# Strassen's scheme for the first feed-forward products of a transformer layer

## What was changed

The 54 chunks after the first ten are taken in 27 pairs. For each pair and each of the two weights, the product is seen as 2 x 2 blocks: two hidden chunks by two halves of the contraction (8 chunks of features each), times two halves of the contraction by two halves of the tokens. Seven products of eight matmuls each replace the 64 matmuls. The sums and differences of the inputs (T1, T6, T7 and two in place) are formed once; those of the weights, five for each pair and weight, on VectorE; ScalarE copies three partial results out of PSUM and VectorE combines them with what TensorE adds up after. Each of the last three products is added onto the earlier content of its bank.

The sums T1, T6, T7 and the weight sums lie in `lnx`, which held hidden chunks 16 to 31 before. Hidden chunks 0 to 15 are therefore written to device memory after their butterflies and read back to `lnx` after the last pair; hidden chunks 48 to 63 take their place in `att`. The products with W2 begin with chunks 16 to 47.

Also changed: the LayerNorm statistics of the two main token blocks are taken from sums of four feature chunks, formed on VectorE, by 16 matmuls instead of 64; ScalarE squares, and no longer casts, there.

```diff
--- before.py
+++ after.py
...
+NPAIR = (FCH - F0) // 2
+QUAD = [1, 2, 3, 6, 4, 5, 7]
+SUM_USED = [1, 2, 6]
...
             if c < 16:
                 return att[:, c * NTOK:(c + 1) * NTOK]
-            if c < 32:
-                return lnx[:, (c - 16) * NTOK:(c - 15) * NTOK]
-            return xhid[:, (c - 32) * NTOK:(c - 31) * NTOK]
+            if c < 48:
+                return xhid[:, (c - 16) * NTOK:(c - 15) * NTOK]
+            return att[:, (c - 48) * NTOK:(c - 47) * NTOK]
...
+        def xblock(c, s):
+            return {(0, 0): 0, (1, 1): 1, (0, 1): 2, (1, 0): 3}[c // 8, s]
+        def xf(c, s, n=1):
+            base = xblock(c, s) * HB + c % 8 * SUB
+            return xcv[:, base:base + n * SUB]
+        XB = [xcv[:, n * HB:(n + 1) * HB] for n in range(4)]
+        T1, T6, T7 = [lnx[:, n * HB:(n + 1) * HB] for n in range(3)]
+        WSUM = [lnx[:, 3 * HB + n * NTOK:3 * HB + (n + 1) * NTOK] for n in range(4)]
+        RHS = {1: T1, 2: XB[0], 3: XB[2], 4: XB[3], 5: XB[1], 6: T6, 7: T7}
+        sil4 = [[rb[:, :].bitcast(BF16)[:, (2 * j + s) * SUB:(2 * j + s + 1) * SUB] for s in range(2)] for j in range(2)]
+        M1 = [half(sc, 0), sv[:, :].bitcast(F32)]
+        M2 = half(sc, 1)
+        M3 = [rd[:, :], sk[:, :].bitcast(F32)]
+        QB = [dict(a=0, c=1, d=2, b=3), dict(a=4, c=5, d=6, b=7)]
...
+        for k in range(NPAIR):
+            for f in (F0 + 2 * k, F0 + 2 * k + 1):
+                L1[f, 0] = ring_load(d_w1[f], "sg", 7 * (k + 1))
+            for f in (F0 + 2 * k, F0 + 2 * k + 1):
+                L3[f, 0] = ring_load(d_w3[f], "sl", 7 * (k + 1))
...
+            def quad_stat(b, q):
+                if q == 0:
+                    E.wait_ge(S["amu"], b)
+                    E.wait_ge(S["vvar"], b)
+                E.wait_ge(S["vxs"], 4 * (b - 2) + q + 1)
+                E.matmul(bank(6), onesc[:, :], xsum(b, q), start=(q == 0), stop=(q == 3), skip_group_check=True)
+                E.wait_ge(S["vqs"], 4 * (b - 2) + q + 1)
+                E.matmul(bank(7), onesc[:, :], sqs(b, 4 * q), start=(q == 0), stop=(q == 3),
                          skip_group_check=True).then_inc(S["pst"], 1)
...
+            def pair_hadamard(k):
+                E.wait_ge(S["lp"], 4 * (k + 1))
+                for j in range(2):
+                    for s in range(2):
+                        E.matmul(bank(4 + 2 * j + s), h128_sb[:, :], sil4[j][s], start=True, stop=True).then_inc(S["fh"], 1)
+            def quad(k, v):
+                q = 2 * k + v
+                la, lb = quad_loads(q)
+                A, Bw = wbuf(la), wbuf(lb)
+                s1, s2, s5 = [WSUM[(3 * q + i) % 4] for i in range(3)]
+                lhs = {1: s1, 2: s2, 3: A[:, 0:1024], 4: Bw[:, 1024:2048], 5: s5, 6: Bw[:, 0:1024], 7: A[:, 1024:2048]}
+                out = {1: "a", 2: "d", 3: "c", 4: "d", 5: "c", 6: "b", 7: "a"}
+                for n, m in enumerate(QUAD):
+                    if m == 1:
+                        E.wait_ge(S["ws"], 5 * q + 1)
+                        if q == 0:
+                            E.wait_ge(S["tf"], 4)
+                            E.wait_ge(S["fsi"], 2 * F0 - 1)
+                        elif q == 1:
+                            E.wait_ge(S["amu"], 8)
+                            E.wait_ge(S["vvar"], 8)
+                            E.wait_ge(S["fhc"], 2 * F0)
+                        elif v:
+                            E.wait_ge(S["fhc"], 2 * F0 + 2 * k)
+                        else:
+                            E.wait_ge(S["gd"], 6 * (k - 1) + 4)
+                    elif m == 2:
+                        E.wait_ge(S["ws"], 5 * q + 2)
+                        if q == 0:
+                            E.wait_ge(S["vap"], 96)
+                        elif not v:
+                            E.wait_ge(S["gd"], 6 * (k - 1) + 5)
+                    elif m == 3:
+                        wait_w(E, la)
+                        if q == 0:
+                            hadamard(2 * F0 - 1)
+                            E.wait_ge(S["tf"], 16)
+                            E.wait_ge(S["fsi"], 2 * F0)
+                        elif not v:
+                            E.wait_ge(S["gd"], 6 * k)
+                    elif m == 6:
+                        E.wait_ge(S["ws"], 5 * q + 4)
+                    elif m == 4:
+                        wait_w(E, lb)
+                        E.wait_ge(S["lc" if v else "gc"], 3 * k + 2)
+                        if q == 0:
+                            E.wait_ge(S["tf"], 20)
+                    elif m == 5:
+                        E.wait_ge(S["lc" if v else "gc"], 3 * k + 3)
+                    else:
+                        E.wait_ge(S["ws"], 5 * q + 5)
+                    for c in range(8):
+                        mm = E.matmul(bank(QB[v][out[m]]), lhs[m][:, c * 128:(c + 1) * 128],
+                                      RHS[m][:, c * SUB:(c + 1) * SUB], start=(n < 4 and c == 0), stop=(c == 7),
+                                      skip_group_check=True)
+                    mm.then_inc(S["sl" if v else "sg"], 1)
+                    if m == 6 and k and not v:
+                        pair_hadamard(k - 1)
+            for k in range(NPAIR):
+                quad(k, 0)
...
+            E.wait_ge(S["gd"], 6 * NPAIR)
+            E.wait_ge(S["gs"], 4 * NPAIR)
+            E.wait_ge(S["bfv"], len(BF_LIST))
             for u in range(4):
+                unit(0, u, (1, 2), u == 0)
+                if u == 0:
+                    pair_hadamard(NPAIR - 1)
+            unit(1, 0, (1, 2), True)
+            unit(1, 1, (1, 2))
+            for u in range(4):
+                E.wait_ge(S[f"hr{u}"], 16)
+                unit(0, u, (0,))
+            unit(1, 2, (1, 2, 0))
...
+            def quad_sums(b, q):
+                n = 4 * (b - 2) + q
+                E.wait_ge(S[f"xm{b - 2}"], 16)
+                E.wait_ge(S["vap"], nap)
+                if n:
+                    E.wait_ge(S["vxs"], n)
+                E.tensor_tensor(two(rc[:, :]), pair(x_sb, 2 * q, b - 2), pair(x_sb, 2 * q + 1, b - 2), ALU.add
+                                ).then_inc(S["vxh"], 1)
+                E.wait_ge(S["vxh"], n + 1)
+                E.wait_ge(S["dv"], HEAD0 + 3)
+                E.tensor_tensor(xsum(b, q), half(rc, 0), half(rc, 1), ALU.add).then_inc(S["vxs"], 1)
+                E.wait_ge(S["asq"], 24 + 4 * n + 4)
+                w = xcv[:, 4 * q * SUB:(4 * q + 4) * SUB]
+                E.tensor_tensor(w[:, 0:NTOK], w[:, 0:NTOK], w[:, NTOK:2 * NTOK], ALU.add).then_inc(S["vqh"], 1)
+                E.wait_ge(S["vqh"], n + 1)
+                E.tensor_tensor(w[:, 0:SUB], w[:, 0:SUB], w[:, SUB:NTOK], ALU.add).then_inc(S["vqs"], 1)
...
+            def weight_sums(q):
+                la, lb = quad_loads(q)
+                wait_w(E, la)
+                wait_w(E, lb)
+                A, Bw = wbuf(la), wbuf(lb)
+                a11, a12, a21, a22 = A[:, 0:1024], A[:, 1024:2048], Bw[:, 0:1024], Bw[:, 1024:2048]
+                for i, (x, y) in enumerate([(a11, a22), (a21, a22), (a11, a12)]):
+                    n = 3 * q + i
+                    if n >= 4:
+                        p = (n - 4) // 3
+                        E.wait_ge(S["sl" if p % 2 else "sg"], 7 * (p // 2) + SUM_USED[(n - 4) % 3])
+                    E.tensor_tensor(WSUM[n % 4], x, y, ALU.add).then_inc(S["ws"], 1)
+                E.wait_ge(S["ws"], 5 * q + 3)
+                E.tensor_tensor(a21, a21, a11, ALU.subtract).then_inc(S["ws"], 1)
+                E.tensor_tensor(a12, a12, a22, ALU.subtract).then_inc(S["ws"], 1)
+            def quad_c22(k, v):
+                dn = S["ld" if v else "gd"]
+                E.wait_ge(S["lc" if v else "gc"], 3 * k + 3)
+                E.tensor_tensor(M3[v], M3[v], M2, ALU.subtract).then_inc(dn, 1)
+                E.wait_ge(dn, 6 * k + 1)
+                E.tensor_tensor(M1[v], M1[v], M3[v], ALU.add).then_inc(dn, 1)
+                E.wait_ge(dn, 6 * k + 2)
+                E.wait_ge(S["sl" if v else "sg"], 7 * k + 4)
+                E.tensor_tensor(M1[v], bank(QB[v]["b"]), M1[v], ALU.add).then_inc(dn, 1)
+            def quad_c11(k, v):
+                dn = S["ld" if v else "gd"]
+                E.wait_ge(S["sl" if v else "sg"], 7 * k + 7)
+                if not v:
+                    E.wait_ge(S["gs"], 4 * k + 2)
+                E.tensor_tensor(M3[v], bank(QB[v]["a"]), M3[v], ALU.add).then_inc(dn, 1)
+                E.wait_ge(dn, 6 * k + 4)
+                E.tensor_tensor(M3[v], bank(QB[v]["d"]), M3[v], ALU.add).then_inc(dn, 1)
+                E.wait_ge(dn, 6 * k + 5)
+                E.tensor_tensor(M3[v], M3[v], bank(QB[v]["c"]), ALU.subtract).then_inc(dn, 1)
+            def gated(j, s, lin):
+                E.tensor_tensor(sil4[j][s], sil4[j][s], lin, ALU.mult).then_inc(S["lp"], 1)
...
+            for k in range(NPAIR):
+                if k:
+                    quad_c11(k - 1, 1)
+                    E.wait_ge(S["ld"], 6 * k)
+                    gated(0, 0, M3[1])
```

(236 more changed lines are left out.)

87 lines of the change are left out of this document (35 added, 52 removed).

## The program it belongs to

```python
def _L0_ffn_ref(x, W1, W2, W3):
    up_gate = jnp.einsum('bsd,hd->bsh', x, W1)
    up_lin = jnp.einsum('bsd,hd->bsh', x, W3)
    hidden = jax.nn.silu(up_gate) * up_lin
    hidden = fwht(hidden)
    out = jnp.einsum('bsh,dh->bsd', hidden, W2)
    return out

x = x + _L0_attn_ref(_layernorm(x), ...)
x = x + _L0_ffn_ref(_layernorm(x), W1, W2, W3)
```

## Baseline

| what | value |
|---|---|
| median of 3 runs | 2252.42 us (2252.41 to 2432.64) |
| profiled execution | 2252.78 us |
| span of its slowest core | 2251.2 us |
| all cores | 2247.9 to 2251.2 us, granted clock 0.997 to 0.998 |
| PE busy | 2215.8 us (98%), 10208 matmuls |
| DVE busy | 931.3 us (41%) |
| ACT busy | 594.9 us (26%) |
| POOL busy | 179.8 us (8%) |
| chain that ended last | PE 94%, DVE 3%, DMA 1%, issue 1%, ACT 1% |

### One profiled run, no edit

How to read it: one execution, slowest core, us unless ns; L and a number is a source line. 1 busy time by engine, 2 the same in 40 slices (tenths; PEclk the granted TensorE clock), 3 DMA queues, 4 the chain that set the end, 5 groups by cost and what they waited for, 6 DMA issues and landing times.

```text
span 2251.2 us, 27776 instructions; the slowest of 8 cores (2247.9 to 2251.2 us)
## 1 busy us (share of the span) xinstructions
PE 2215.8 (98%) x10208; PEld 998.8 (44%) x10208; DVE 931.3 (41%) x1443; ACT 594.9 (26%) x880; POOL 179.8 (8%) x344
## 2 busy tenths in 40 slices
PE   6999999999999999999999999999999999999999
PEld 2444444444444444444444444444444444444444
DVE  4757767642232057621242113311331385444442
ACT  3346357664445344411111111111111100000000
POOL 2000000000000101111000000000000000000000
PEclk8999999999999999999999999999999999999999
DMA  9743444444444827798744444444444337555552
GB/s 153 204 67 66 76 75 76 75 72 72 74 75 76 130 48 115 118 144 170 174 75 73 72 73 74 75 75 75 76 75 75 66 67 155 116 112 113 113 114 65
DMA packets 60435, 213.71 MB, mean 95 GB/s; under 512 B 6288, under 2 KB 6416, under 8 KB 60304
## 3 DMA queue, kind: packets, MB, share of 16 engines
q0 software_dynamic: 48960, 178.28, 48.0%
q1 hardware_dynamic: 11344, 33.66, 4.8%
HBM read 373.40 MB, written 16.78 MB: 173 GB/s over the span
## 4 chain that ended last, share of the span: by engine, by line
PE 94%; DVE 3%; DMA 1%; issue 1%; ACT 1%; POOL 0%; DVEq 0%; ACTq 0%; POOLq 0%
PE ps L286 70%; PE ps L545 20%; DMA xcv<-wv 1%; PE ps L499 1%; DVE rc L616 1%; PE ps L310 0%; PE ps L303 0%; PE ps L401 0%; PE ps L419 0%; PE ps L444 0%; PE ps L441 0%; DVE xcv L619 0%; PE ps L324 0%; DVE rc L767 0%; DVE rc L764 0%
## 5 line engine op out<-in xcount | busy, mean ns | idle before, releaser
L286 PE MATMUL ps<-xcv,wring 128*128 128x512 bf16 x4608 | 1008.4, 379 | 0.8 <-DVE xcv L619 0.6
L286 PEld LDWEIGHTS ps<-xcv,wring 128*128 128x128 bf16 x4608 | 450.3, 98 | 544.4 <-issue 1.8
L286 PE MATMUL ps<-lnx,wring 128*128 128x512 bf16 x1536 | 343.1, 379 | 0.0
L783 DVE TENSOR_TENSOR rd<-sc,ps 128x1024 bf16<-128x1024 bf16 x54 | 66.0, 1221 | 555.3 <-PE ps L286 555.3
L286 PEld LDWEIGHTS ps<-lnx,wring 128*128 128x128 bf16 x1536 | 150.3, 98 | 181.2
L1101 ACT ACTIVATE sc<-ps 128x1024 bf16<-128x1024 f32 x54 | 55.3, 1024 | 662.6 <-PE ps L286 662.6
L286 PE MATMUL ps<-att,wring 128*128 128x512 bf16 x1024 | 229.7, 379 | 0.0
L545 PE MATMUL ps<-x_sb,wring 128*128 128x512 bf16 x960 | 217.3, 379 | 0.0
L1143 POOL DMA_DIRECT2D wring<-w x208 | 109.8, 529 | 1225.4 <-PE ps L286 844.4
L286 PEld LDWEIGHTS ps<-att,wring 128*128 128x128 bf16 x1024 | 100.2, 98 | 120.7
L545 PEld LDWEIGHTS ps<-x_sb,wring 128*128 128x128 bf16 x960 | 93.9, 98 | 113.3
(11 more groups left out here) (168 smaller groups left out, 1744.0 us busy)
## 6 DMA issues: line engine op xcount, KB each, us to landing
wring<-w POOLq DMA_DIRECT2D x208, 512.0 KB, 5.2
wring<-wk POOLq DMA_DIRECT2D x28, 512.0 KB, 5.2
wring<-wv POOLq DMA_DIRECT2D x28, 512.0 KB, 5.5
x_sb<-x SPq DMA_DIRECT2D x2, 4096.0 KB, 25.0
wring<-wq POOLq DMA_DIRECT2D x16, 512.0 KB, 5.2
wring<-wg POOLq DMA_DIRECT2D x16, 512.0 KB, 5.1
wring<-wo POOLq DMA_DIRECT2D x16, 512.0 KB, 6.5
res<-x_sb SPq DMA_DIRECT2D x8, 1024.0 KB, 26.5
```

The source lines that it names most:

```text
L286: mm = E.matmul(bank(bk), wv[:, c * 128:(c + 1) * 128], rhs(c), start=(c == 0), stop=(c == NCH - 1), skip_group_check=True)
L783: E.tensor_tensor(prod[:, :], sil[:, :], bank(2, 2), ALU.mult).then_inc(S["fpr"], 1)
```

## Measured

The edit saved 3.9% of the run time.

The changed kernel takes 2164.72 us (median of 4 runs), the kernel before 2252.41 us on the same chip: 87.7 us less, ratio 0.961 with a 95% interval of 0.9591 to 0.9629. The cores' spans are 2155.2 to 2162.6 us, at a granted clock of 0.996 to 0.998. Some sets of runs held a few executions far above the others (2428.92 us here), in which cores of a die ran at a lower clock; the ratios leave them out, and so do the medians and differences from here on, which makes 2164.49 and 2252.41 us here, 87.9 us apart.

A forecast was written before the change was run, and what follows sets the result against it. The prediction took TensorE to bound the kernel where the change acts. A gain of 103.5 us from removed matmuls, less 10 us of added waits, gave 2159 us, within 2146 to 2186 us.

The forecast's parts named there:

- Removed matmuls count in full: Where the change acts, TensorE is always busy, so 480 fewer matmuls at 0.2157 us take 103.5 us off.
- VectorE's added work fits, narrowly: In each pair, 23.4 us of VectorE work fits beside 25.0 us of TensorE work.
- The pair with two butterflies costs perhaps 3 us: In the one pair with two butterflies, VectorE needs about 29 us, which costs perhaps 3 us.
- The wider statistics cost about 3 us: In eight early steps short on TensorE, the added wide VectorE sums for the statistics cost about 3 us.
- The results read back beside the weight tiles cost 4 us: At the change to the second products, 4 MB come back beside six weight tiles, costing 4 us.
- The other side: In each pair the copy-sum-gate-copy chain misses its slot by over 4 us, giving back over 108 us: 2260 us (0.05).

## Afterwards

### Why the prediction was right

The main cause of the outcome is the number of matmuls: the kernel was bound by TensorE, the change takes 480 of its 10208 matmuls away, 0.2157 us each, and nearly all of the work that this puts on VectorE and ScalarE is hidden. With an eighth product given back to each pair and weight (432 matmuls), and all the rest of the scheme in place, the kernel took 2253.4 us, as long as before (2253.2 us beside it) and 88.9 us above the 2164.5 us of the changed kernel.

**Removed matmuls count in full: right.** 103.5 us were forecast from 480 x 0.2157 us. TensorE's busy time fell by 100.1 us; the other 3.2 us are matmuls that ran slower behind two waits, told below. Through twenty pairs on end, 500.73 us, it never stopped. The Trainium skill, "TensorE: Matmul & The Clock Gate", section "Wait — 56ns, not 53.3ns?", gives 215.7 ns from one matmul of 512 columns to the next at the full clock. The trace agrees: a pair of 116 matmuls took 25.04 us, 0.2159 us each.

**VectorE's added work fits, narrowly: right.** The step summed 23.4 us of VectorE work in a pair of 25.0 us of TensorE work. Measured: 22.15 us in 25.04 us. The sum was a little high, because operations without a wait between them start 0.60 us apart and each was counted at 0.69 us. "Narrowly" was shown by eight more VectorE operations (about 5.2 us) in each of 26 pairs: the kernel took 2293.32 us, 128.8 us more than the changed kernel and 1.8% more than the kernel before.

**The pair with two butterflies costs perhaps 3 us: mechanism right, size too small.** TensorE waited 3.02 us. Behind the wait the granted clock was 0.55, near its lower level of 1.2 GHz, and eight matmuls took 3.26 instead of 1.73 us. So this pair cost 4.55 us. With the butterflies spread so that no pair has two, that wait was gone and the kernel took 2160.99 us, 3.5 us less.

**The wider statistics cost about 3 us: right, a little high.** TensorE waits for them three times, 2.3 us in all. With the new statistics as the only change, the kernel before went from 2251.9 to 2244.3 us, 7.6 us less (8.1 us between the profiled cores), where 10.4 us of removed matmuls less 2.3 us are 8.1 us.

**The results read back beside the weight tiles cost 4 us: mechanism right, size too small.** While 4 MB came back, the four W2 tiles that go to `xcv` took 22.5 us to land instead of 13.0 us. VectorE waited 4.08 and 3.67 us for them before its folds, and TensorE 1.7 and 3.0 us for the folds, and its next 16 matmuls took 1.69 us longer at a lower clock: 6.4 us. With the reload cut to 1/64, the tiles landed in 13.4 us, these waits were gone, and two runs took 2158.04 and 2158.49 us, 6 us less than the changed kernel (a third took 2163.01 us, with a wait of 2.87 us elsewhere). Two readings in the step were off. It gave TensorE about 21 us of other work ahead of the tiles, and the trace has 68 matmuls there, 14.7 us. It took 25.0 us as the time of 4 MB alone, and that was the median of two transfers of 4 MB issued 0.4 us apart, which landed after 18.8 and 31.2 us. That both transfers share what the core can move fits the share of the DMA engines, 0.95 to 1.02 from 1710 to 1740 us. The Trainium skill, "DMA: Bandwidth & Descriptors", section "Issuing engines are not separate DMA queues", says that transfers issued by ScalarE, SyncE or GpSimd run on the same 16 engines and interleave. The trace agrees: with the reload on SyncE's queue beside them the tiles on GpSimd's queue took 22.5 us, with it cut 13.4 us.

**Left out of the sum: the start and the end of the pairs.** TensorE waited 1.3 and 0.84 us for ScalarE's copies at 1046 and 1097 us. The copies stand behind VectorE, and VectorE waited 4.5 us for weight tiles between 1030 and 1110 us, while the residual went to device memory (DMA share 1.01). No run tested this stretch without that transfer. At the end TensorE waited 0.8 us for the input of the last Hadamard products and 0.5 us behind the folds.

The account closes. The added losses are 2.3 (statistics), 2.1 (start of the pairs), 4.6 (two butterflies), 0.8 + 6.4 + 0.5 (change to the second products): 16.7 us. A wait of 1.7 us that the kernel before had for VectorE at the change to the second products went away. 103.5 - 16.7 + 1.7 = 88.5 us; the spans of the slowest cores differ by 88.6 us. The forecast had 10 us of losses where 15 us came (16.7 less 1.7), so 2159 us came out as 2164.7 us.

**The other side did not come, but it was near.** The way to it was a copy-sum-gate-copy chain that misses its slot in every pair. Once all pairs had their weight tiles in time, it missed it in one, by 3.0 us, where the butterfly work was about 5.2 us longer. So the other pairs had about 2.2 us to spare, as an estimate. With eight more VectorE operations (about 5.2 us) in each of 26 pairs, the chain missed in 25; the pair in which it didn't has no butterfly. TensorE's idle time grew by 3.5 us a pair, and in most pairs slower matmuls followed (1.5 us a pair on the mean): 5.0 us a pair in all, 128.8 us.

### What to carry to other kernels

Where TensorE never stops, a scheme with fewer matmuls pays their full price, as long as the sums around it stay under TensorE's time for the same piece of work. Count not only the sum but the latest time at which each copied or combined result must be there: here VectorE was busy for 88% of a pair and all of it was hidden, and 5 us more in a pair cost all of the gain. A wait of some 3 us can cost half as much again, because the matmuls behind it can run at the lower clock. Spread side work evenly, and keep a bulk transfer out of the stretch in which the next stage's first tiles must land.

### What the runs showed of the hardware

- The clock fell behind both waits of 3.02 us in the changed kernel (0.55 granted in the next 3.45 us after one, 0.67 in the next 5.14 us after the other), and not behind one of 1.68 us (1.00 granted in the next 3.55 us). With the reload cut, a wait of 2.87 us was followed by eight matmuls in 3.26 instead of 1.73 us.
- A longer wait did not always do it. With eight more VectorE operations in a pair TensorE waited 3.4 to 3.8 us in most pairs, and the granted clock was 0.95 over 550 us. Behind four of these waits, of 3.42 and 3.43 us, the next 16 matmuls took their usual 3.45 us at 1.00.
- Where the matmuls were slower, the slowing was 1.53 us in the pair with two butterflies, 1.69 us at the change to the second products, and 1.69 us in the pair shown of the run with more VectorE work.
- In that run neither TensorE (490.56 of 550 us) nor VectorE (489.59 us) was busy all the time. In the pair from 1285.35 us the chain of work that ended last runs 7.0 us through TensorE, then through VectorE's operations to 1313.9 us, then through ScalarE's copies to the next matmul at 1315.65 us.
